# Mode weights of a spectral layer in pieces of 16 output channels on two queues, the first set during the x stage

**Trace summary.** One profiled execution on the slowest core, in us unless ns is written; L12 is line 12 of the kernel. 1 busy time (PEld: TensorE's weight loads), 2 busy tenths in 40 slices (PEclk: granted clock), 3 DMA queues, 4 the chain that ended last, 5 costly groups with the idle time before them and its releaser, 6 DMA issues.

```text
span 1063.2 us, 18722 instructions; the slowest of 8 cores (1044.5 to 1063.2 us)
## 1 busy us (share of the span) xinstructions
PE 896.9 (84%) x7876; PEld 746.2 (70%) x7876; DVE 530.2 (50%) x712; ACT 657.4 (62%) x697; POOL 324.5 (31%) x210
## 2 busy tenths in 40 slices
PE   2778742449997897999999998996899799999996
PEld 1333312447656896999999986563898799999996
DVE  0211121024544454666777776555355466677775
ACT  0112111125667674888999984564774888999993
POOL 0000011100000001665677776000000466677774
PEclk9889975788998786888999999999787788999999
DMA  7999999949995993244444466995996044444444
GB/s 214 278 276 277 267 210 210 218 94 199 207 210 140 233 255 87 80 139 139 158 160 159 158 189 162 205 209 114 245 227 199 8 147 145 139 159 159 160 161 156
DMA packets 87810, 190.09 MB, mean 179 GB/s; under 512 B 11152, under 2 KB 14768, under 8 KB 85680
## 3 DMA queue, kind: packets, MB, share of 16 engines
q1 hardware_dynamic: 77376, 170.87, 59.5%
q0 software_dynamic: 4224, 16.78, 7.7%
q10 hardware_dynamic: 6128, 1.25, 0.7%
HBM read 120.44 MB, written 68.44 MB: 178 GB/s over the span
## 4 chain that ended last, share of the span: by engine, by line
PE 54%; DMA 12%; ACT 7%; DVE 3%; issue 1%; SPq 1%; ACTq 0%; DVEq 0%
PE psum L730 13%; PE psum L755 12%; PE psum L746 11%; DMA normed<-image 6%; PE psum L677 6%; PE psum L737 6%; ACT image L767 4%; PE psum L648 3%; DMA gathered<-x 3%; PE psum L715 2%; DMA soft<-x 1%; DMA sign<-x 1%; ACT image L815 1%; ACT along_w L831 1%; ACT gathered L838 1%
## 5 line engine op out<-in xcount | busy, mean ns | idle before, releaser
L867 POOL TENSOR_TENSOR soft<-soft,sign 128x1024 f32<-128x1024 f32 x64 | 137.4, 2146 | 531.7 <-ACT soft L835 531.7
L551 POOL TENSOR_TENSOR freq<-soft 128x512 f32<-128x512 f32 x128 | 160.5, 1275 | 5.0
L715 PE MATMUL psum<-mix,image 128*128 128x128 f32 x1024 | 143.9, 315 | 12.0 <-DVE image L944 6.8
L715 PEld LDWEIGHTS psum<-mix,image 128*128 128x128 f32 x1024 | 142.3, 230 | 13.3 <-DVE image L944 7.9
L755 PE MATMUL psum<-wht_full,along_h 128*128 128x128 f32 x1024 | 139.9, 294 | 10.2 <-DVE along_h L991 10.1
L730 PEld LDWEIGHTS psum<-wht_full,gathered 128*128 128x128 f32 x992 | 129.2, 208 | 18.6 <-issue 16.6
L755 PEld LDWEIGHTS psum<-wht_full,along_h 128*128 128x128 f32 x1024 | 133.1, 206 | 11.6 <-issue 11.6
L730 PE MATMUL psum<-wht_full,gathered 128*128 128x128 f32 x992 | 135.5, 295 | 1.1 <-ACT gathered L838 0.9
L746 PE MATMUL psum<-wht_full,freq 128*128 128x128 f32 x1024 | 132.5, 286 | 0.0
L746 PEld LDWEIGHTS psum<-wht_full,freq 128*128 128x128 f32 x1024 | 126.7, 202 | 0.5 <-issue 0.4
L838 ACT ACTIVATE gathered<-image 128x1024 f32<-128x1024 f32 x62 | 126.6, 2042 | 0.0
(11 more groups left out here) (75 smaller groups left out, 1040.7 us busy)
## 6 DMA issues: line engine op xcount, KB each, us to landing
image<-x SPq DMA_DIRECT2D x16, 2048.0 KB, 27.4
resid<-normed SPq DMA_DIRECT2D x63, 512.0 KB, 3.7
y<-resid SPq DMA_DIRECT2D x63, 512.0 KB, 2.8
normed<-image SPq DMA_DIRECT2D x24, 1024.0 KB, 9.9
xin<-x SPq DMA_DIRECT2D x80, 256.0 KB, 7.5
image<-w_re POOLq DMA_DIRECT2D x4, 2048.0 KB, 19.9
image<-w_im POOLq DMA_DIRECT2D x4, 2048.0 KB, 20.8
gathered<-x SPq DMA_DIRECT2D x16, 256.0 KB, 7.7
```

The source lines that it names most:

```text
L551: engine.tensor_tensor(freq[:, i % 2, s], part[:, :, 0], part[:, :, 1], op).then_inc(freq_made, 1)
L715: mm = pe.matmul(psum[:, bank + q // 4, P * (q % 4):P * (q % 4) + P], image[:, at:at + P], k["mix"][:, :], start=True, stop=True)
L867: pool.tensor_tensor(part, part, sign[:, i % 2, :], ALU.mult).then_inc(soft_made, 1)
```

**Starting point.**

- median of 2 runs: 1069.33 us (1068.6 to 1070.05)
- profiled execution: 1065.02 us
- its slowest core, span: 1063.2 us
- spans of its 8 cores: 1044.5 to 1063.2 us
- TensorE busy: 896.9 us (84%)
- ScalarE busy: 657.4 us (62%)
- VectorE busy: 530.2 us (50%)
- DMA bytes: 190.09 MB, mean 179 GB/s
- queue q1 (SyncE's loads and stores): 170.87 MB, 59.5% of 16 engines' span
- GpSimd's queue (q0), the mode weights: 16.78 MB, 7.7% of 16 engines' span

**Reference program.**

```python
x_ft = jnp.fft.rfft2(x, axes=(-2, -1))                     # x: (16, 64, 256, 256)
top = jnp.einsum('bixy,ioxy->boxy', x_ft[:, :, :MX, :MY], w1)      # w1, w2: (64, 64, 16, 16), re and im
bot = jnp.einsum('bixy,ioxy->boxy', x_ft[:, :, H - MX:, :MY], w2)
...                                                        # zeros elsewhere
x_spec = jnp.fft.irfft2(out_ft, s=(H, W), axes=(-2, -1))
x_loc = jnp.einsum('oi,bixy->boxy', conv_w, x) + conv_b[None, :, None, None]
h = jax.nn.gelu(x_spec + x_loc + x, approximate=False)
...                                                        # group norm over 32 groups
f = fwht(fwht(x, axis=-1), axis=-2)                        # second layer
f = jnp.einsum('oc,bchw->bohw', Wq, f)
f = jnp.sign(f) * jnp.maximum(jnp.abs(f) - T, 0.0)
y = ifwht(ifwht(f, axis=-1), axis=-2) + x
```

**Change tried.** The weights are no longer cut by rows of modes but by output channels. Each of the four tensors (w1 and w2, real and imaginary) is loaded in four pieces of 16 output channels, 1 MB each, in runs of 16 KB. The real parts go on SyncE's queue, the imaginary parts on GpSimd's. The pieces of w1 go to the upper half of `image` and are issued between the groups of x; those of w2 go to the lower half, each as one buffer of x comes free. TensorE waits for all of w1 before its first 16 product sets, and for all of w2 before the last 16. The loads that bring the spectrum back are issued by ScalarE instead of SyncE.

```diff
--- before.py
+++ after.py
@@ -110,9 +110,9 @@
 
     GROUP = 8
     BUFS = 4
-    XS = 8
     groups = batch * C // GROUP
-    chunks = NX // XS
+    W_PIECES = 4
+    W_ROWS = C // W_PIECES
     PRODUCTS = 3
     ROWS_OUT = PRODUCTS * batch
     ON_CHIP = C * YS
@@ -130,8 +130,8 @@
 
 
         xin = t["image"][:, 0:HL * W // 2].rearrange("p (n c q) -> p n c q", n=BUFS, c=GROUP)
-        chunk_places = t["image"].rearrange("p (n o m) -> p n o m", n=chunks, o=C)
-        wts = [chunk_places[:, (k + chunks // 2) % chunks] for k in range(chunks)]
+        halves = t["image"].rearrange("p (n q) -> p n q", n=2)
+        wts = [halves[:, 1 - n].rearrange("p (o x y) -> p o x y", o=C, x=MODES) for n in range(2)]
 
         fwd_h, fwd_w = sb("fwd_h", [P, 2, NPP]), sb("fwd_w", [P, 2, NY])
         identity, mix_sign = sb("identity", [P, P]), sb("mix_sign", [P, P])
@@ -156,7 +156,7 @@
         spec_stored = [sem(f"spec_stored{n}") for n in range(SPECS)]
         raw_in = [sem(f"raw_in{b}") for b in range(batch)]
         modes_made, modes_negated = sem("modes_made"), sem("modes_negated")
-        w_in = [sem(f"w_in{n}") for n in range(2 * chunks)]
+        w_in = [[sem(f"w{n + 1}_{part}_in") for part in ("re", "im")] for n in range(2)]
         mode_done, mode_copied = sem("mode_done"), sem("mode_copied")
         mode_stored = [sem(f"mode_stored{n}") for n in range(len(mixed))]
         block = ctx.enter_context(nc.Block())
@@ -176,6 +176,13 @@
             for n, name in enumerate(("conv_b", "gn_w", "gn_b")):
                 loads.append((t["cols"][half, n:n + 1], a[name].rearrange("(c n) -> c n", n=1)))
 
+        def load_weights(engine, n, piece, part):
+
+            name = (("w1_re", "w1_im"), ("w2_re", "w2_im"))[n][part]
+            o = slice(W_ROWS * piece, W_ROWS * piece + W_ROWS)
+            engine.dma_start(wts[n][C * part:C * part + C, o].rearrange("i o x y -> i (o x y)"),
+                             a[name][:, o].rearrange("i o x y -> i (o x y)")).then_inc(w_in[n][part], 16)
+
         @block.sync
         def _(sp):
 
@@ -186,13 +193,12 @@
 
                     sp.wait_ge(h_done, 2 * (g + 1 - BUFS))
                 sp.dma_start(xin[:, g % BUFS], x_g[g]).then_inc(x_in[g % BUFS], 16)
-
-            for b in range(batch):
-                for n in range(SPECS):
-                    sp.wait_ge(spec_stored[n], 16 * (b + 1) * (C // GROUP // SPECS))
-                for half in range(2):
-                    sp.dma_start(raw[C * half:C * half + C, b].rearrange("p r y k -> p (r y k)"),
-                                 spectrum_dram[b].rearrange("c m k -> c (m k)")).then_inc(raw_in[b], 16)
+                if g >= BUFS and g % 2 == 0 and g < BUFS + 2 * W_PIECES:
+                    load_weights(sp, 0, (g - BUFS) // 2, 0)
+            for piece in range(W_PIECES):
+
+                sp.wait_ge(h_done, 2 * (groups - BUFS + piece + 1))
+                load_weights(sp, 1, piece, 0)
             for n in range(NX // STORED):
 
                 sp.wait_ge(mode_copied, STORED * (n + 1))
@@ -205,22 +211,13 @@
 
         @block.gpsimd
         def _(pool):
-            for k in range(chunks):
-                if k < 2:
-
-                    pool.wait_ge(x_in[(groups - 2) % BUFS], 16 * (groups // BUFS))
-                else:
-
-                    pool.wait_ge(h_done, 2 * (groups - BUFS + 2 * (k - 1)))
-                first = k * XS < MODES
-                x0 = k * XS if first else 2 * MODES - (k + 1) * XS
-                for part, name in enumerate(("w1_re", "w1_im") if first else ("w2_re", "w2_im")):
-                    if k >= 1:
-
-                        pool.wait_ge(w_in[2 * k + part - 2], 16)
-                    pool.dma_start(wts[k][C * part:C * part + C],
-                                   a[name][:, :, x0:x0 + XS, :].rearrange("i o x y -> i o (x y)")
-                                   ).then_inc(w_in[2 * k + part], 16)
+            for piece in range(W_PIECES):
+                pool.wait_ge(h_done, 2 * (2 * piece + 1))
+                load_weights(pool, 0, piece, 1)
+            for piece in range(W_PIECES):
+
+                pool.wait_ge(h_done, 2 * (groups - BUFS + piece + 1))
+                load_weights(pool, 1, piece, 1)
 
         @block.tensor
         def _(pe):
@@ -275,12 +272,12 @@
 
 
             pe.wait_ge(modes_negated, batch)
-            for k in range(chunks):
+            for k in range(2):
                 for part in range(2):
-                    pe.wait_ge(w_in[2 * k + part], 16)
-                for xi in range(XS):
-                    q = k * XS + xi
-                    x_local = xi if q < MODES else XS - 1 - xi
+                    pe.wait_ge(w_in[k][part], 16 * W_PIECES)
+                for xi in range(MODES):
+                    q = k * MODES + xi
+                    x_local = xi if k == 0 else MODES - 1 - xi
                     if q >= SLOTS:
 
                         pe.wait_ge(mode_copied, q - SLOTS + 1)
@@ -289,7 +286,7 @@
                             y = YS * j + s
                             mm = pe.matmul(psum[NY * j:NY * j + ROWS_OUT, q % SLOTS, C * s:C * s + C],
                                            kept_modes[:, :, :, q, y].rearrange("p b s -> p (b s)"),
-                                           wts[k][:, :, MODES * x_local + y], start=True, stop=True)
+                                           wts[k][:, :, x_local, y], start=True, stop=True)
                     mm.then_inc(mode_done, 1)
 
         @block.scalar
@@ -321,6 +318,12 @@
                 if g + 1 < groups:
                     copy_projections(g + 1)
                 store_spectrum(g)
+            for b in range(batch):
+                for n in range(SPECS):
+                    act.wait_ge(spec_stored[n], 16 * (b + 1) * (C // GROUP // SPECS))
+                for half in range(2):
+                    act.dma_start(raw[C * half:C * half + C, b].rearrange("p r y k -> p (r y k)"),
+                                  spectrum_dram[b].rearrange("c m k -> c (m k)")).then_inc(raw_in[b], 16)
             for b in range(batch):
                 act.wait_ge(modes_made, b + 1)
                 act.activation(kept_modes[:, b, 0], kept_modes[:, b, 2], ACT.Copy, scale=-1.0
```

**Forecast.** The prediction took the DMA engines as the limit, with the second phase waiting for the products' end. X later by 38 us, round trip 13 shorter and 21 of pauses gone gave +4 us: 1073 us, range 1057 to 1088.

**Outcome.** Run time went up by 2.5%.

The changed kernel takes 1099.25 us (median of 11 runs, 1085.58 to 1105.17), the kernel before 1070.48 us (median of 10). The ratio is 1.0249, with a 95% interval of 1.016 to 1.0337: slower by about 27 us, where 1073 us was forecast. That is clear of the noise; whether it is more than 2% the interval leaves open. The forecast was wrong. Each ratio here compares fast executions alone, while a median takes in all of them, those in the chip's slower state too.

What follows compares the result with a forecast made beforehand.

Steps and rivals of the forecast that it cites:

- The DMA engines are the limit where the change acts: X stage and the weights after it: x moves 278 GB/s at DMA share 0.96, weights 216 GB/s at 1.04.
- w1 costs x 30 us, w2 beside the last groups 8, so x ends 38 us later: X stage: 8.4 MB of w1 cost 30 us, some 3 MB of w2 another 8; x ends near 177, not 139.
- The spectrum's round trip shrinks by 13 us: Between last x and products: only 5 MB, 19 us, remain behind x, so the spectrum's way through DRAM shortens by 13 us.
- The 21 us of pauses in the products go: Mode products: TensorE's five pauses, 21.1 us, taken for instruction loading held up by the weights, vanish with quiet engines.
- The sum of +4: End of the products: +38 for x, -13 for the round trip, -21 for the pauses; near 235.5 instead of 231.4 us.
- If the 16 KB runs move faster than x, w1 costs 20 us, the products end near 217 and the kernel takes 1055: X stage, the other side: w1 costs 20 us instead of 30, round trip practically undisturbed; no chance of its own given.

**Why the prediction was wrong.**

1073 us was forecast and 1099.25 measured. The main cause: every transfer of weights is written to one half of the partitions, 0 to 63 or 64 to 127, and in that form, beside x, a byte holds the DMA engines 1.3 to 1.4 times as long as a byte of x did before (217 against 288 GB/s as medians over the cores, 205 against 288 on core 0). The change put 8.4 MB of it between the groups of x and 4.6 MB beside its last ones, on engines that were already full, ahead of the chain that everything waits for. With the same transfers written to every other partition instead, nothing else changed, the kernel took 0.9945 of the time before, where the change took 1.0249; spread over all 128 partitions it took 0.9919. In both of these kernels the weights lie in the wrong places, so they show what the traffic costs and are no replacement for the change.

The Trainium skill, page "SBUF — State Buffer", section "Door 1: The DMA port swizzle", says that partitions 0 to 63 reach only 8 of 16 DMA ports, for at most 218 GB/s, and 64 to 127 the other 8. The traces agree in the main: beside x such transfers ran at 205 to 233 GB/s over the eight cores, some above the figure of the Trainium skill, and at 335 to 364 once a transfer covered partitions of both halves. That ports are the mechanism is the Trainium skill's statement; the runs show the dependence on which partitions are covered. The Trainium skill, on the same page, section "Can I just issue two DMAs to hit both halves?", says that two transfers at once, one to each half, gained only 6% over a single one. Here they added up in part: with w1 issued behind x, both queues moved next to nothing but weights from 170 to 190 us, real parts to one half and imaginary parts to the other, at 245 to 268 GB/s over the eight cores. The weights of before, from GpSimd's queue alone, had moved at 197 to 206; they were read in shorter runs, and which of the two made the difference is not shown. It does not help beside x: the x stage still fell from 274 to 233 GB/s.

Step by step:

- "The DMA engines are the limit where the change acts": right. On core 0 their share was 0.96 before and 1.01 after in 20 to 120 us, and the price of a byte decided the result.
- "w1 costs x 30 us, w2 beside the last groups 8, so x ends 38 us later": this is the step that failed. It priced weights at x's 278 GB/s, on the belief that longer runs would bring them there, although the weight stretch of before stood at 216 GB/s with full engines, and it counted 3 MB of w2. Up to the last use of x the weights on GpSimd's queue ran at 221 GB/s (median over the cores, 215 to 234), and by then 4.6 MB of w2 had moved (3.9 to 5.7, the bytes of both queues beyond x and w1). So w1 and w2, less the 0.8 MB of weights that moved ahead of the last x before, are 12.2 MB, and 12.2 / 0.221 = 55 us; 57 were measured (138.6 to 195.6 over the cores). At 278 GB/s the same bytes give 44 us: of the 19 us that the forecast fell short, about 11 are the rate and about 6 the amount of w2. With transfers over 128 partitions the same sum is 11.5 / 0.343 = 33 us, and 30 were measured.
- x itself, which the prediction left at its rate, got dearer beside such transfers. If the real parts cost on SyncE's queue what the imaginary parts cost on GpSimd's, x ran at an estimated 262 GB/s against 287 before, 11 us more; with weights over all 128 partitions it is 285. With the 55 us that is 66, and it still came to 57, as the engines' idle time ahead of the last x shrank from 8 us to 1.
- "The spectrum's round trip shrinks by 13 us": nearly right. From the last use of x to the start of the products the eight cores went from 44 to 33 us. One part is given back by ScalarE issuing both images' reloads only after the last group: VectorE makes both sets of operands one behind the other, over 4 us each, where before the first set was ready at 149 us on core 0, ahead of the wait for the second.
- "The 21 us of pauses in the products go": right. The products run in one block of 28.7 us on core 0. That they wait for instruction loading was argued from their spacing and is not shown; that they belong to the saturated stretch is, since they are absent in every kernel whose products start after the traffic.
- The sum of +4 thus becomes 57 - 11 - 21 = +25 us at the end of the products, and the kernel lost about 27.
- "If the 16 KB runs move faster than x, w1 costs 20 us, the products end near 217 and the kernel takes 1055": run length was the wrong condition, as weights in 16 KB runs did not pass x's rate. Weights that do, at 343 GB/s up to the last x, came from covering both halves of the partitions, and even then x ended 28 to 30 us later, the products at 224 to 227 us, and the kernel gained 0.6 to 0.8%, not the 1.3% of that case.

The placement has a share that depends on the price. With w1 issued behind x and the weights still written to one half of the partitions, the kernel took 1.0132, about half of the loss, and the products ended 13 us earlier than with the change, though still 12 us later than before. A reading of the traces that fits, and that no run isolates: apart from each other both sides are cheaper, x at 290 GB/s of engine time in 20 to 120 us (median over the cores) and the weights behind it at about 250, where beside each other they ran at an estimated 262 and at 221. With weights over 128 partitions, beside which x keeps its rate, the same move changed the products' end by 0.2 us. Holding back w2 alone moved the last x 18 us forward and the products 1 us: what x gained, the spectrum behind it lost to the same weights.

**What to carry to other kernels.**

Price a transfer by the rate at which transfers of its own shape ran in the trace (bytes over the time their packets held the engines), not by the rate of a neighbour: run length was the visible difference here, and the partitions covered were the one that counted. Take that rate over all cores, as one core can lie 6% off the median (205 against 217 GB/s here). Before moving a load under a stage whose DMA share is already near 1, add its engine time to that stage in full, and ask what it does to the stage's own transfers. Moving a load later within the same chain can merely shift the wait, as w2 held back did. Where a tile has two halves that come from two tensors, a layout that lets each transfer cover both halves of the partitions is worth more than a longer run; no kernel here had it with the weights in the right places, and the two that covered both halves with the wrong weights gained under 1% over the kernel before.

**What the runs showed that was not expected.**

- Weights in runs of 512 bytes and of 16 KB cost nearly the same with 64 neighbouring partitions a transfer: medians of 202 and 217 GB/s over the cores (206 and 205 on core 0), the latter beside x.
- Every other partition, 64 of them, runs at 355 GB/s on core 0, all 128 at 361 (median 352 for both): faster than x at 288, which is written to 128 partitions but read in runs of 2 KB.
- Transfers to one half of the partitions slow the full-width transfers beside them: x from 287 to an estimated 262 GB/s.
- A wait may move without a gain: the last x 18 us earlier, the products 1 us.
